# New orders of work on all five engines of a conv gate kernel on eight cores: GpSimd takes 30 of the 64 adds in place of 22, and 57 clock-keeping matmuls stand in place of 151

## The chip, the cores and the metric

The kernel runs on the 8 cores of one Trainium2 chip (two dies of four cores). Every core works on its own 8 of the 64 images, with no exchange. The metric is the device time of the slowest core, in microseconds. Each core has five engines, each with an instruction list of its own that it works off in order: TensorE (PE), VectorE (DVE), ScalarE (ACT), GpSimd (POOL) and SyncE (SP, which here issues the DMA transfers). They meet only in semaphores.

## The reference

`x` is 64 x 256 x 56 x 56 in f32; `W1` is 196 x 3136, `W2` 3136 x 196.

```
g = groupnorm(x, 32 groups of 8 channels)       # mean and variance over 8 x 3136 values, per image
y = mean over the 256 channels of g             # 64 x 3136
y = sigmoid(relu(y @ W1.T) @ W2.T)              # 64 x 3136 gates
y[the 1568 smallest of each image] = 0          # by argsort
out = x + y, broadcast over the 256 channels
```

## The kernel before

**Data.** An image is 3.2 MB in SBUF, 128 partitions of 2 channels. There are six slots, so images 6 and 7 go into the slots of 0 and 1 when these are stored. All images are read once and written once: 25.7 MB each way for a core, and 5 MB of weights and tables. The images are worked on in four pairs (0,1), (2,3), (4,5), (6,7).

**Stages of an image.** PE sums the channels of a group (`sums`, L332, two halves h and two channel sets: four groups of 8 matmul records); ACT copies the sums out (`sum_rows`, L543); PE and ACT make means (`pilot`, `means`); ACT squares the image in four pieces (`square`, L574; images 0 and 1 on DVE, L748); PE, ACT and POOL make variance (`var`, `variance_of`) and the coefficient 1/std (POOL `coefficients`, L673 to L681); PE turns it all into the channel mean of each pixel (`to_pixels`, L377 and L381, fourteen small matmul records and two), and ACT keeps it (`keep_pixels`, L596).

**Stages of a pair.** PE: `first_layer` (L408), `hidden_units` (L415), `second_layer` (L440); ACT: the sigmoid (L616). Then the ranking: DVE counts the gates under a candidate (`count`, L774), PE adds the counts up over the partitions (`totals`, L448, the last one L451), DVE takes three bits of the threshold from it (`narrow_down`, L779 and L784). Ten such steps, and then DVE's `count_ties` and `mask` (L792 to L810) make the masked gates. For exactness the gates are held as three bf16 terms: ACT makes a narrow copy (`split`, L624) and POOL adds it as a correction (`split`, L690), twice a pair; `count_ties` waits for the second one ahead of L799.

**Adds.** Each pair has 16 pieces (8 of an image). PE spreads the gate of a piece to all partitions (`spread`, L474) in one of three PSUM banks. The piece is then added to x either by DVE, from PSUM (L737), or, if it is in `ON_POOL`, copied to SBUF by ACT (`copy_spread`, L635, four buffers) and added by POOL (L700). A spread waits until the bank of three pieces ago is read. A store of some pieces of an image (`store`, L257 to L259) waits until they are added.

**Order.** All orders are lists written out: PE's `run([...])`, ACT's `run([...])`, and the `for task, *args in [...]` of POOL, DVE and SP. Names in PE's: S sums, M0 pilot, M means, V var, X to_pixels, L1, H, L2 the layers, T totals, SP spread, W keep_clock. In ACT's: R sum_rows, U0, U, Q square, V, K keep_pixels, A, E, Z sigmoid, D split, G copy_spread. POOL's: B coefficients, D split, A add. DVE's: C count, ND narrow_down, CT, MK, A. SP's: L and LA load, S store; a load into a slot that was used waits until its stores have landed.

**Keepers.** `keep_clock` (W, L488) issues matmuls of 128 x 512 on constants whose result nobody reads; the lists hold 151 of them.

Of the kernel before, what the change touches and what calls it, by code (L numbers as in the profile page):

```python
# [85 lines left out]
def gate_kernel(nc, x, w1, w1_rest, w2, w2_rest, table, count_table, out):  # L86
# [4 lines left out]
    with ExitStack() as ctx:  # L91
# [213 lines left out]
        def _(pe):  # L305
# [559 lines left out]
```

## Time and profile before

| | |
|---|---|
| median of 3 runs | 191.69 us (191.1 to 192.29) |
| span of the profiled execution, slowest core | 191.4 us (cores 186.0 to 191.4) |
| busy: PE, DVE, ACT, POOL | 144.4, 109.4, 74.1, 59.6 us |
| mean granted clock of the profiled core | 0.812 |
| DMA | 56.80 MB, mean 297 GB/s |
| adds on DVE | 42 of 967 ns, 38.5 us |
| adds on POOL | 22 of 1850 ns, 40.4 us |
| keepers on PE | 145 records, 42.9 us busy |

The page divides the span into 40 slices of 4.8 us; the trace is then asked for stretches of chosen length, for the instructions of an engine in order of time, and for who waited for whom. Times count from the start of the span. The trace has 145 of the 151 keepers. PE's matmuls are pipelined, so the busy time of a group is somewhat more than what it adds.

### The profile page before, as it was taken

To read this page: it belongs to the slowest core of one execution; us is meant where nothing else is said; L and a number is where in the kernel's file an instruction comes from. 1 tells how busy PE (TensorE), PEld (TensorE's weight loads), DVE (VectorE), ACT (ScalarE), POOL (GpSimd) and SP (SyncE) were. 2 spreads that over 40 slices of the span, in tenths; PEclk is the share of its full clock that TensorE was granted. 3 is DMA by queue.
4 is the path that set the end of the run, shared out by engine and by line. 5 is a ranking of instruction groups with operands and counts; after the bars stand their busy time and mean duration, and the time that the engine had idled before them with its cause. 6 is when DMAs were issued, how large, how long until landed. Compare 5 with 4: busy or idle time off the path is not lost.

```text
span 191.4 us, 3337 instructions; the slowest of 8 cores (186.0 to 191.4 us)
## 1 busy us (share of the span) xinstructions
PE 144.4 (75%) x1271; PEld 62.9 (33%) x1271; DVE 109.4 (57%) x284; ACT 74.1 (39%) x173; POOL 59.6 (31%) x60
## 2 busy tenths in 40 slices
PE   0049999998969699999999999999999731147200
PEld 0013454642323422554624452344463110011000
DVE  0049496003657559911546685995686877889400
ACT  2001112013858466846864673697002540013200
POOL 6000010103000436002302025862203989729910
PEclk9999999999999858888679698886978965555555
DMA  5999999999999999997999999999911688089997
GB/s 135 250 303 321 334 353 312 348 301 351 328 326 328 330 321 329 397 367 177 268 327 378 196 323 273 389 356 346 350 67 72 265 338 337 0 341 377 362 349 250
DMA packets 13432, 56.80 MB, mean 297 GB/s; under 512 B 1108, under 2 KB 2644, under 8 KB 13284
## 3 DMA queue, kind: packets, MB, share of 16 engines
q1 hardware_dynamic: 13128, 56.30, 88.1%
q10 hardware_dynamic: 288, 0.29, 0.6%
q8 instruction: 10, 0.16, 0.3%
q14 instruction: 6, 0.05, 0.1%
HBM read 30.90 MB, written 25.69 MB: 296 GB/s over the span
## 4 chain that ended last, share of the span: by engine, by line
PE 46%; DMA 15%; SPq 14%; DVE 10%; POOL 5%; issue 3%; ACT 2%; POOLq 1%; ACTq 0%
DMA xs<-x 15%; SPq L249 11%; PE net_bank L488 9%; PE sums_ps L332 9%; PE spread_ps L474 6%; PE net_bank L408 6%; PE stat_bank L381 5%; PE net_bank L440 5%; DVE marks L774 4%; POOL xs L700 4%; DVE xs L737 2%; SPq L279 2%; PE count_bank L448 2%; DVE count_consts L784 1%; DVE count_consts L779 1%
## 5 line engine op out<-in xcount | busy, mean ns | idle before, releaser
L488 PE MATMUL net_bank<-count_consts 128*128 128x512 f16 x145 | 42.9, 424 | 12.7 <-DMA count_consts<-count_table 12.1
L700 POOL TENSOR_TENSOR xs<-xs,gate_copy 128x784 f32<-128x784 f32 x22 | 40.4, 1850 | 31.8 <-ACT gate_copy L635 31.8
L737 DVE TENSOR_TENSOR xs<-xs,spread_ps 128x784 f32<-128x784 f32 x42 | 38.5, 967 | 10.0 <-PE spread_ps L474 9.8
L574 ACT ACTIVATE marks<-xs,small 128x1568 uint8<-128x1568 f32 x24 | 38.5, 1603 | 0.5
L774 DVE TENSOR_SCALAR_CACHE_REDUCE marks<-gates,count_consts 128x392 uint8<-128x392 f32 x40 | 24.8, 621 | 21.3 <-ACT gates L616 20.0
L332 PE MATMUL sums_ps<-xs,consts 128*32 128x392 f32 x256 | 30.3, 564 | 1.4 <-DMA xs<-x 1.3
L474 PE MATMUL spread_ps<-masks,count_consts 128*128 128x392 bf16 x64 | 21.8, 414 | 6.3 <-DVE masks L810 3.1
L488 PEld LDWEIGHTS net_bank<-count_consts 128*128 128x128 f16 x145 | 13.6, 109 | 29.4 <-DMA count_consts<-count_table 12.1
L748 DVE BATCH_NORM_STATS2 masks<-xs 128x6 f32<-128x392 f32 x32 | 15.2, 552 | 12.0 <-DMA count_consts<-count_table 12.0
L635 ACT COPY gate_copy<-spread_ps 128x392 f32<-128x392 f32 x22 | 10.4, 486 | 28.2 <-PE spread_ps L474 26.0
L779 DVE SCALAR_TENSOR_TENSOR count_consts<-count_bank,count_consts 128x16 int32<-128x16 f32 x40 | 7.0, 174 | 20.6 <-PE count_bank L448 20.5
L543 ACT ACTIVATE group_sums<-sums_ps 128x392 f32<-128x392 f32 x16 | 7.9, 492 | 25.7 <-PE sums_ps L332 25.7
L673 POOL TENSOR_SCALAR small<-small 128x1 f32<-128x1 f32 x6 | 2.1, 355 | 45.0 <-ACT small L585 45.0
L448 PE MATMUL count_bank<-count_consts,small 128*128 128x16 f16 x40 | 7.4, 186 | 10.4 <-DVE marks L774 10.2
L676 POOL TENSOR_TENSOR small<-small,consts 128x1 f32<-128x1 f32 x8 | 5.2, 644 | 29.5 <-ACT small L582 29.0
L474 PEld LDWEIGHTS spread_ps<-masks,count_consts 128*128 128x128 bf16 x64 | 5.6, 107 | 26.6 <-DVE xs L737 16.7
L381 PE MATMUL stat_bank<-small,group_sums 128*128 128x4 f32 (+1 forms) x112 | 14.3, 252 | 0.0
L408 PE MATMUL net_bank<-w_sb,pixels 128*32 128x196 f32 (+1 forms) x224 | 14.3, 407 | 0.0
L381 PEld LDWEIGHTS stat_bank<-small,group_sums 128*128 128x128 f32 (+1 forms) x112 | 13.4, 190 | 0.5
L440 PE MATMUL net_bank<-w_sb,hidden 128*32 128x392 f32 x128 | 13.5, 528 | 0.0
L448 PEld LDWEIGHTS count_bank<-count_consts,small 128*128 128x128 f16 x40 | 4.3, 108 | 20.2 <-DVE marks L774 16.9
L408 PEld LDWEIGHTS net_bank<-w_sb,pixels 128*32 128x32 f32 (+1 forms) x224 | 7.7, 132 | 5.4 <-issue 1.9
(62 smaller groups left out, 110.3 us busy)
## 6 DMA issues: line engine op xcount, KB each, us to landing
xs<-x SPq DMA_DIRECT2D x32, 784.0 KB, 24.3
out<-xs SPq DMA_DIRECT2D x18, 784.0 KB, 12.4
out<-xs SPq DMA_DIRECT2D x5, 1568.0 KB, 6.2
w_sb<-w SPq DMA_DIRECT2D x1, 2352.0 KB, 27.6
out<-xs SPq DMA_DIRECT2D x5, 392.0 KB, 3.4
w_sb<-w SPq DMA_DIRECT2D x2, 784.0 KB, 29.1
out<-xs SPq DMA_DIRECT2D x1, 1176.0 KB, 6.0
w_sb<-w_rest SPq DMA_DIRECT2D x2, 392.0 KB, 29.9
```

The lines of the kernel that those rows point to most:

```text
L249: sp.dma_start(xs[:, n % SLOTS, t2, cols], x_v[n, :, t2, cols]).then_inc(loaded[n % SLOTS][h][t2], 16)
L332: last = t.matmul(sums_ps[32 * q:32 * q + 32, b, 0:PIECE], channel_to_rows, xs[:, n % SLOTS, t2, lo:lo + PIECE], start=t2 == 0, stop=t2 == 1)
L381: last = t.matmul(pixel_ps[0:m, k * QUARTERS:(k + 1) * QUARTERS], group_sums[:, n % 2, lo:lo + m], coef, start=False, stop=k == CHUNKS - 1)
L408: last = t.matmul(parts_ps[32 * q:32 * q + 32, :], pixels[0:m, 2 * c:2 * c + 32], w1_sb[0:m, c, :], start=k == 0, stop=k == CHUNKS - 1)
L440: last = t.matmul(net_ps[32 * q:32 * q + 32, :], hidden[:, u, window:window + 2 * ROWS], w2_sb[:, u, half, q, :], start=c == 0, stop=c == 3)
L448: t.matmul(totals_ps, wide(below, P), row_to_copy, start=True, stop=True).then_inc(totalled, 1)
L474: t.matmul(spread_ps[j % SPREADS][:, 0:PIECE], wide(terms[:, 2 * c + a:2 * c + a + 1], P), upper(masks[:, pair % 2, :]), start=True, stop= ...
L488: t.matmul(bank[:, :], before, before.unsqueeze(1).to_broadcast([P, 4, P]), start=True, stop=True)
L574: sc.activation(unread, xs[:, n % SLOTS, t2, h * CUT:(h + 1) * CUT], ACT.Square, bias=minus_shift[n % 2], accum_out=squares[n % 2][:, j:j ...
L700: nc.gpsimd.tensor_tensor(values, values, gate, ALU.add).then_inc(pool_added, 1)
L737: v.tensor_tensor(values, values, gate, ALU.add).then_inc(added, 1)
L774: v.tensor_scalar(ties, gates[:], value[k], None, ALU.is_lt, ALU.add, accum_out=below).then_inc(counted, 1)
```

## The change

Only the lists and `ON_POOL` change; no helper does.

- `ON_POOL`: per pair 2, 5, 9, 6 pieces on POOL become 3, 12, 10, 5. So 34 adds on DVE in place of 42.
- Keepers: 57 in place of 151.
- SP: the loads of image 5 stand behind the first three stores of image 0.
- DVE: two adds of pair 0 stand inside the ranking of pair 1; three adds of pair 1 (before six) stand ahead of the ranking of pair 2, none inside it, and one behind its mask; six of pair 2 ahead of the last ranking or in it.
- PE, ACT: the statistics of an image, layers, spreads and copies in a new order.

The core of the diff:

```diff
-ON_POOL = ((2, 4), (2, 6, 7, 10, 15), (2, 5, 7, 10, 11, 12, 13, 14, 15), (2, 5, 7, 10, 13, 15))
+ON_POOL = ((2, 4, 6), (0, 2, 4, 6, 7, 8, 9, 10, 11, 12, 13, 14), (1, 3, 5, 7, 9, 10, 11, 13, 14, 15), (2, 5, 8, 11, 14))
...
-            run([(W, 9), (S, 0, 0, 2), (W, 11), (S, 0, 2, 4), (W, 4), (M, 0), (W, 5), (S, 1, 0, 1), (V, 0),
+            run([(W, 7), (S, 0, 0, 2), (W, 3), (S, 0, 2, 3), (W, 6), (S, 0, 3, 4), (W, 1), (M, 0), (W, 2),
```

SP, around the loads of image 5 and the stores of image 0. Before:

```order
L249 DMA xs<-x 128x1568 x16
L259 DMA out<-xs 256x1x784 x4
L249 DMA xs<-x 128x1568 x4
L259 DMA out<-xs 256x1x784 x4
L249 DMA xs<-x 128x1568 x4
```

Now:

```order
L249 DMA xs<-x 128x1568 x12
L259 DMA out<-xs 256x1x784 x3
L249 DMA xs<-x 128x1568 x4
L259 DMA out<-xs 256x1x784
L249 DMA xs<-x 128x1568 x4
```

The sixteen loads of images 2 to 5 are now twelve (2 to 4), three stores of image 0, and the four of image 5.

POOL, from the coefficient of image 7 (three rows) to the end (L690 or L701 are the corrections of the gates of pair 3, except where the text says pair 2; L700 or L711 the adds). Before:

```order
L673 TENSOR_SCALAR small<-small 128x1
L676 TENSOR_TENSOR small<-small,consts 128x1
L681 TENSOR_TENSOR small<-consts,small 128x4
L700 TENSOR_TENSOR xs<-xs,gate_copy 128x2x392 x4
L690 TENSOR_TENSOR masks<-gates,narrow 128x392
L700 TENSOR_TENSOR xs<-xs,gate_copy 128x2x392
L690 TENSOR_TENSOR masks<-masks,narrow 128x392
L700 TENSOR_TENSOR xs<-xs,gate_copy 128x2x392 x10
```

Now, where the first L701 is the second correction of pair 2:

```order
L684 TENSOR_SCALAR small<-small 128x1
L687 TENSOR_TENSOR small<-small,consts 128x1
L692 TENSOR_TENSOR small<-consts,small 128x4
L711 TENSOR_TENSOR xs<-xs,gate_copy 128x2x392
L701 TENSOR_TENSOR masks<-masks,narrow 128x392
L711 TENSOR_TENSOR xs<-xs,gate_copy 128x2x392 x12
L701 TENSOR_TENSOR masks<-gates,narrow 128x392
L711 TENSOR_TENSOR xs<-xs,gate_copy 128x2x392 x2
L701 TENSOR_TENSOR masks<-masks,narrow 128x392
L711 TENSOR_TENSOR xs<-xs,gate_copy 128x2x392 x5
```

Five adds stood between that coefficient and the last correction; now fifteen stand there, and two more corrections.

PE, the end of pair 2's ranking (L448 or L454 the count matmuls) and the first layer of pair 3 (L408 or L414). Before:

```order
L448 MATMUL count_bank<-count_consts,small 128x16
L315 MATMUL stat_bank<-small,consts 32x4 x4
L488 MATMUL net_bank<-count_consts 128x512 x3
L448 MATMUL count_bank<-count_consts,small 128x16
L488 MATMUL net_bank<-count_consts 128x512 x3
L377 MATMUL stat_bank<-small 128x28
L381 MATMUL stat_bank<-small,group_sums 16x4
L381 MATMUL stat_bank<-small,group_sums 128x4 x2
L448 MATMUL count_bank<-count_consts,small 128x16
L381 MATMUL stat_bank<-small,group_sums 128x4 x4
L488 MATMUL net_bank<-count_consts 128x512 x2
L451 MATMUL count_bank<-small,count_consts 128x1
```

Now:

```order
L454 MATMUL count_bank<-count_consts,small 128x16
L480 MATMUL spread_ps_1<-masks,count_consts 128x392
L480 MATMUL spread_ps_2<-masks,count_consts 128x392
L480 MATMUL spread_ps_0<-masks,count_consts 128x392
L480 MATMUL spread_ps_1<-masks,count_consts 128x392
L454 MATMUL count_bank<-count_consts,small 128x16
L383 MATMUL stat_bank<-small 128x28
L387 MATMUL stat_bank<-small,group_sums 16x4
L387 MATMUL stat_bank<-small,group_sums 128x4 x6
L457 MATMUL count_bank<-small,count_consts 128x1
L414 MATMUL net_bank<-w1_sb,pixels 32x196 x28
```

The last four spreads of pair 1 moved into pair 2's ranking, and the keepers left it.

## Rows read from the trace of the kernel before

**Rows 1.** The page: busy tenths in 40 slices, granted clock, DMA.

```profile
PE   0049999998969699999999999999999731147200
PEclk9999999999999858888679698886978965555555
DMA  5999999999999999997999999999911688089997
```

**Rows 2.** Stretches: busy time per engine, then PEclk, DMA share, GB/s.

```profile
86.00:96.00 10.00, 10.00 (x91) 5.13 (x84) 3.56 (x14) 7.33 (x18) 2.87 (x5) 0.75 0.88 225
...
139.00:147.50 8.50, 8.21 (x88) 4.79 (x88) 6.55 (x16) 1.09 (x4) 1.36 (x1) 0.80 0.09 33
...
167.50:190.60 23.10, 7.04 (x16) 1.41 (x16) 10.76 (x13) 2.91 (x6) 10.90 (x6) 0.50 0.95 346
```

**Rows 3.** DVE in order of time: start, duration, instruction, idle before and releaser.

```profile
89.56 0.62 DVE L774 TENSOR_SCALAR_CACHE_REDUCE marks<-gates,count_consts 128x392 uint8<-128x392 f32 x1 [7.33 <-ACT gates L616]
...
111.56 0.57 DVE L810 TENSOR_TENSOR masks<-masks,marks 128x392 f32<-128x392 f32 x1
...
120.35 0.62 DVE L774 TENSOR_SCALAR_CACHE_REDUCE marks<-gates,count_consts 128x392 uint8<-128x392 f32 x1
...
151.54 0.62 DVE L774 TENSOR_SCALAR_CACHE_REDUCE marks<-gates,count_consts 128x392 uint8<-128x392 f32 x1 [0.39 <-ACT gates L616]
...
155.63 0.17 DVE L779 SCALAR_TENSOR_TENSOR count_consts<-count_bank,count_consts 128x16 int32<-128x16 f32 x1 [0.29 <-PE count_bank L448]
...
166.38 0.62 DVE L799 SCALAR_TENSOR_TENSOR masks<-gates,count_consts,masks 128x392 f32<-128x392 f32 x1
...
168.78 0.57 DVE L810 TENSOR_TENSOR masks<-masks,marks 128x392 f32<-128x392 f32 x1
```

**Rows 4.** SP's issues of stores in order of time.

```profile
70.08 2.50 SPq L259 DMA_DIRECT2D out<-xs  x2
...
166.28 0.53 SPq L259 DMA_DIRECT2D out<-xs  x1
```

**Rows 5.** POOL in order of time.

```profile
62.98 1.24 POOL L676 TENSOR_TENSOR small<-small,consts 128x1 f32<-128x1 f32 x1
64.31 0.23 POOL L681 TENSOR_TENSOR small<-consts,small 128x4 f32<-128x4 f32 x1
...
75.69 0.56 POOL L676 TENSOR_TENSOR small<-small,consts 128x1 f32<-128x1 f32 x1
...
158.07 0.93 POOL L690 TENSOR_TENSOR masks<-masks,narrow 128x392 f32<-128x392 f32 x1 [1.12 <-ACT narrow L624]
158.96 7.21 POOL L700 TENSOR_TENSOR xs<-xs,gate_copy 128x784 f32<-128x784 f32 x4
```

**Rows 6.** Stretches, keepers (L488) alone: PE, PEld, PEclk, DMA share, GB/s.

```profile
66.00:90.00 24.00, 1.78 (x4) 0.51 (x4) 0.76 0.96 323
90.00:112.00 22.00, 8.08 (x24) 2.46 (x24) 0.77 1.00 292
112.00:144.00 32.00, 11.00 (x35) 3.33 (x35) 0.81 0.86 295
```

**Rows 7.** Who waited for whom: us in total, times, longest.

```profile
DVE count_consts L779 <- PE count_bank L448: 20.5, 36, 2.0
```

**Rows 8.** PE in order of time.

```profile
41.16 2.85 PE L440 MATMUL net_bank<-w_sb,hidden 128*32 128x392 f32 x32
...
57.06 0.87 PE L332 MATMUL sums_ps<-xs,consts 128*32 128x392 f32 x8 [1.26 <-DMA xs<-x]
...
61.85 0.18 PE L451 MATMUL count_bank<-small,count_consts 128*128 128x1 f16 x1 [0.21 <-DVE marks L792]
...
68.98 1.53 PE L332 MATMUL sums_ps<-xs,consts 128*32 128x392 f32 x8
...
140.52 4.34 PE L408 MATMUL net_bank<-w_sb,pixels 16*32 16x196 f32 x56
144.80 0.69 PE L474 MATMUL spread_ps<-masks,count_consts 128*128 128x392 bf16 x3
```

More of the change, by code:

```diff
@@ new lines, in _ @@
+                 (Z, 2), (D, 2, 0), (R, 7, 0), (G, 1, 6), (G, 1, 7), (U0, 7), (G, 1, 8),
+                 (Q, 7, 0, 2), (R, 7, 1), (V, 6), (Q, 7, 2, 3), (U, 7), (G, 1, 9),
+                 (Q, 7, 3, 4), (K, 6), (V, 7), (G, 1, 10), (G, 1, 11), (G, 1, 12), (G, 1, 13),
+                 (D, 2, 1), (G, 1, 14), (K, 7), (A, 3), (E, 3), (G, 2, 1), (G, 2, 3),
+                 (G, 2, 5), (Z, 3), (G, 2, 7), (G, 2, 9), (G, 2, 10), (G, 2, 11), (G, 2, 13),
+                 (G, 2, 14), (D, 3, 0), (D, 3, 1), (G, 2, 15), (G, 3, 2), (G, 3, 5),
@@ L660, in _ @@
+                 (G, 3, 8), (G, 3, 11), (G, 3, 14)])
         @block.gpsimd
@@ L828, in _ @@
[L828 to L832 removed]
+                               (ND, 0, 0), (C, 0, 1), (ND, 0, 1), (C, 0, 2),
@@ new lines, in _ @@
+                               (ND, 0, 2), (C, 0, 3), (ND, 0, 3), (C, 0, 4),
+                               (ND, 0, 4), (C, 0, 5), (ND, 0, 5), (C, 0, 6),
+                               (ND, 0, 6), (C, 0, 7), (ND, 0, 7), (C, 0, 8),
+                               (ND, 0, 8), (C, 0, 9), (ND, 0, 9), (CT, 0),
+                               (MK, 0), (A, 0, 0), (A, 0, 1), (A, 0, 3),
+                               (A, 0, 5), (A, 0, 7), (A, 0, 8), (A, 0, 9),
+                               (A, 0, 10), (A, 0, 11), (A, 0, 12), (A, 0, 13),
@@ new lines, in _ @@
+                               (C, 1, 0), (ND, 1, 0), (C, 1, 1), (ND, 1, 1),
+                               (C, 1, 2), (ND, 1, 2), (C, 1, 3), (A, 0, 14),
+                               (ND, 1, 3), (C, 1, 4), (A, 0, 15), (ND, 1, 4),
+                               (C, 1, 5), (ND, 1, 5), (C, 1, 6), (ND, 1, 6),
+                               (C, 1, 7), (ND, 1, 7), (C, 1, 8), (ND, 1, 8),
+                               (C, 1, 9), (ND, 1, 9), (CT, 1), (MK, 1),
+                               (A, 1, 1), (A, 1, 3), (A, 1, 5), (C, 2, 0),
@@ new lines, in _ @@
+                               (ND, 2, 0), (C, 2, 1), (ND, 2, 1), (C, 2, 2),
+                               (ND, 2, 2), (C, 2, 3), (ND, 2, 3), (C, 2, 4),
+                               (ND, 2, 4), (C, 2, 5), (ND, 2, 5), (C, 2, 6),
+                               (ND, 2, 6), (C, 2, 7), (ND, 2, 7), (C, 2, 8),
+                               (ND, 2, 8), (C, 2, 9), (ND, 2, 9), (CT, 2),
+                               (MK, 2), (A, 1, 15), (A, 2, 0), (A, 2, 2),
+                               (A, 2, 4), (A, 2, 6), (A, 2, 8), (C, 3, 0),
@@ new lines, in _ @@
+                               (ND, 3, 0), (C, 3, 1), (ND, 3, 1), (C, 3, 2),
+                               (ND, 3, 2), (C, 3, 3), (ND, 3, 3), (C, 3, 4),
+                               (A, 2, 12), (ND, 3, 4), (C, 3, 5), (ND, 3, 5),
+                               (C, 3, 6), (ND, 3, 6), (C, 3, 7), (ND, 3, 7),
+                               (C, 3, 8), (ND, 3, 8), (C, 3, 9), (ND, 3, 9),
+                               (CT, 3), (MK, 3), (A, 3, 0), (A, 3, 1),
+                               (A, 3, 3), (A, 3, 4), (A, 3, 6), (A, 3, 7),
@@ L833, in _ @@
+                               (A, 3, 9), (A, 3, 10), (A, 3, 12), (A, 3, 13),
+                               (A, 3, 15)]:
                 task(*args)
```

126 lines of the change are left out of this document (58 added, 68 removed).

## The prediction

> **What bounds the kernel now.** I read the slices of the span first. The DMA engines are full until about 139 us, nearly idle for two slices, thin once more before 169, and full to the end; TensorE (PE) is full from 66 to 150 us, and its granted clock is down in many slices [rows 1]. The stretches give the size: DMA share 0.09 for the 8.5 us from 139, and 0.95 from 167.5 to the end [rows 2]. So the question is what is late when DMA is idle. Next I read the end backwards. The last pair's mask is done at 168.78 + 0.57 = 169.35 [rows 3]; the span ends at 191.4, 22.05 us later, in which the last 8 MB go out at 346 GB/s [rows 2]. In that tail is also half an image of pair 2: its store goes out at 166.28, when GpSimd (POOL) is done with its adds (158.96 + 7.21) [rows 4, 5]. Two chains thus end together at 166 to 169: ranking on VectorE (DVE), and adds on POOL. The third reading is how the last ranking got so late. It starts at 151.54 and takes 17.8 us to its mask; its steps wait 0.29 each for PE, the least there is [rows 3]. Ahead of it everyone waits for PE: it is busy without a break from 66 to 144, and of these 78 us 20.9 are clock-keeping matmuls (1.78 + 8.08 + 11.00) [rows 6]. DVE waited 20.5 us in 36 times for the count matmul [rows 7], where 36 x 0.29 = 10.4 is the least; the other 10 are PE being elsewhere. The ranking of pair 1 took 22.6 us to its mask (89.56 to 112.13), 4.8 more than the last one [rows 3].
>
> **The change, step by step.** I follow the new lists with these durations, and carry the time by which a milestone comes earlier.
>
> *Pair 0.* The coefficient of image 2 (64.31) and the pixel matmuls behind it come after the last count matmul at 61.85 [rows 5, 8]. In the new order ScalarE makes the variance of image 2 right behind its last square, before any square of image 3, and the ranking has 6 keepers inside in place of about 30. I get the last count matmul at 58.2, held by the load of image 3 (PE waits for that until 57.06 [rows 8]), and the pixel matmuls at 59 where they were at 64.6. From there to the gates of pair 1 PE is full in both orders, with 4 keepers before (1.78 us) [rows 6] and none after. So the ranking of pair 1 starts at 83.8 in place of 89.56 [rows 3], **5.8 earlier**.
>
> *Pair 1.* After, two adds, two pixel groups and five groups of sums are still between the steps, but 3 keepers in place of 24: I take 20.6 for the 22.6 us. Mask at 104.4 against 112.13, **7.7 earlier**. The ranking of pair 2 started 8.2 us behind that mask (120.35) [rows 3]; in the new ScalarE list two squares of 1.6 us stand ahead of the sigmoid, but no add delays DVE: 9.1, so 113.5, **6.9 earlier**.
>
> *POOL.* 30 adds in place of 22, at 7.21 / 4 = 1.80 [rows 5]: 14.4 us more. Before, POOL idles between pairs; after, it has twelve adds of pair 1 and ten of pair 2, and the last correction of pair 3's gates, on which DVE's mask of pair 3 waits, is behind all of them. The coefficient of image 7 has to wait for its variance: I put that 14.4 us into the ranking of pair 2, at 127.9. Behind it on POOL are 1.2 for the coefficient, fifteen adds of 1.80 and three corrections of 0.93 [rows 5], 31.0 in all, and 0.4 for the handover: 159.3. From the last correction to the mask it is 169.35 - 166.38 = 3.0 us [rows 3]: **162.3** by this chain.
>
> *Ranking chain.* By the same reckoning the mask of pair 2 is at 134.2, 20.7 behind the start of its ranking, if nothing is in its way. Something may be: four DVE operations there read two operands from SBUF (0.57 to 0.62 each, and a scan) [rows 3], and POOL now adds without a pause. The row of before that bears on it: POOL's power operation took 1.24 while DVE made the mask of pair 0, and 0.56 elsewhere [rows 5]. Bounds: nothing, or a wait for a whole add of 1.80 each time, 7.2. I take the middle, 3.6: mask at 137.8. Then 6.7 us from its first spread to the last ranking (144.80 to 151.54) [rows 8, 3] and 17.8 for that: 144.5 and **162.3** too. The first layer of pair 3 (4.34 us [rows 8]) lies under the mask.
>
> The Trainium skill (SBUF — State Buffer, Who interferes with whom) says that a VectorE instruction with two SBUF inputs and a GpSimd instruction that reads SBUF exclude each other, and whichever came first blocks the other fully. The doubled power operation agrees. By the rule in its worst form the 7.2 us are paid in full and the last mask is at 165.9.
>
> *SyncE.* The loads of image 5 are moved behind three stores of image 0, which wait for its adds. Images 0 to 4 and the weights are 20.9 MB; at the 323 GB/s of 66 to 90 [rows 6] they are on the chip at about 67. The first store, issued at 70.08 before [rows 4], I get at 64 to 65, so the DMA engines do not run dry; and the stores of image 0 no longer stand behind image 5, which removes part of the thin stretch 86 to 96 (share 0.88, 225 GB/s) [rows 2]. Image 7 should land some 5 us sooner. If it lands as before, the ranking of pair 2, which has its sums between the count matmuls, loses up to 3.5. I take 1.
>
> *Keepers.* 94 fewer. What the ranking waited for them is counted above. What they leave behind is the clock, which fell in many slices in spite of them [rows 1]. Eight sum matmuls took 1.53 at 68.98, at a grant of 0.5, and 0.87 at the full clock [rows 8]. I take the present mixture for the layers.
>
> **Sum.** Last mask: 162.3 by both chains, plus 1 for image 7, 163.3, against 169.35. The tail stays 22.05: 6.4 MB of pair 3 behind the half image of pair 2; the eleven DVE and five POOL adds (before ten and six) end well within it. 185.4 as a span, 6.0 less than 191.4. The median of the runs before is 0.3 above that span: **185.7**.
>
> **Rivals.**
> 1. *POOL blocks DVE at the mask of pair 2* in full: 165.9 + 1 + 22.05 + 0.3 = 189.3. For: POOL's list has no gap there. Against: an alternation need not lose a whole add each time.
> 2. *The loads bind.* DMA was full until 138 whatever the engines did. If image 7 lands when it did, 2.5 more than I counted: 188.2; if also the engines run dry for 3 us ahead of the first store, 191.
> 3. *The lower clock costs, PE keeps up.* A second layer took 2.85 at the full clock; at the half, by the sums, 2.85 x 1.53 / 0.87 = 5.0, 2.2 more [rows 8]. In pairs 0 to 2 that is +6 on the ranking of pair 2, and both chains carry it: 191.7, no change.
> 4. *Slower: PE becomes the bound through the lower clock.* PE's 78 us without keepers are 57, at a mean grant of about 0.79 [rows 6]. All of it stretched to 0.5 is 90 us, 12 more than now. This decides once the ranking of pair 2 starts past 123 (before 120.35), as then POOL's 46 us from there to its last correction end past 169. Price: 194 to 200. For: the last six slices have the clock at 0.5 [rows 1], without keepers, and the first layer of pair 3 ran at 4.34. Against: much of the work is tiny matmuls that the clock hardly touches.
>
> **Chances.** My sum 0.45, with a range of its own of 182 to 188.5; rival 1 0.14; rival 2 0.13; rival 3 0.14; rival 4 0.14. A measurement tells about 1% from no change, so the marks are 189.8 and 193.6. Faster: my sum, rival 1 and half of rival 2, 0.65; within 1%: the rest of rival 2 and rival 3, 0.21; slower 0.14. Below my sum: no wait at the mask of pair 2, image 7 in time, and the variance of image 7 some 3 us sooner give 181. The range 181 to 193.5 leaves out rival 4 and a little below.
>
> **What would show it.** Right: DVE's last ranking starts at 144 to 146; POOL's last correction ends near 160 with no gap of over 1 us since 128; the idle stretch of DMA at 139 is gone, with smaller ones between 120 and 158 in its place; last mask at 162 to 165. Wrong: the sums of image 7 wait for DMA past 122 (rival 2); mask operations of pair 2 with gaps of 1.8 ahead of them (rival 1); eight sum matmuls at 1.5 and second layers of 5 us throughout (rivals 3 and 4); a tail other than 22 us.

## The result, and the profile after

The changed kernel is slower: 205.07 us median of 5 runs (203.13 to 205.29) against 191.43 us for the kernel before (5 runs, 191.1 to 192.29), a ratio of 1.068 [1.063, 1.074]. The prediction said 185.7, range 181 to 193.5, and gave slower 0.14.

In every run whose profiled execution has its own time beside it, that time is 1.8 us above the longest span; for the changed kernel it was 203.13, with a span of 201.3. The span of before (191.4) is thus from an execution of about 193.2, longer than any of its five times, and my "0.3 between span and median" was an accident of that one execution. The changed kernel's profile is that of its shortest execution, so the two profiles are 9.9 us apart where the medians are 13.6 apart. The executions fall in two states, a faster and a slower one: a ratio is taken from the faster alone and a time in us is the median of all, so that the cost of one and the same edit can differ by up to 2 us between them.

The page of the changed kernel, against [rows 1]:

```profile
span 201.3 us, 3165 instructions; the slowest of 8 cores (196.7 to 201.3 us)
...
PE   0079798998787899997768994999986863137300
...
POOL 6000100100301147101203064685994899909700
PEclk9999958559969559799958789655555797555555
DMA  5999999999999529999999999994072966578997
```

Three things differ. The clock is down from the sixth slice, 25 us into the span, where before had it full for the first 13 slices (62 us; in the stretch 62 to 66 it is 1.00 too). DMA has a hole at 68 to 75, ahead of the first store, where before was full. And the hole at 139 is not gone: slices 28 and 29 (136 to 146) are down to 4 and 0, and slice 31 (151 to 156) to 2. All eight cores are slower (196.7 to 201.3, before 186.0 to 191.4).

Stretches of the changed kernel, core 2 (columns as in [rows 2]):

```profile
15.00:25.00 10.00, 8.65 (x84) 3.58 (x76) 7.73 (x18) 1.58 (x7) 0.76 (x2) 1.00 1.02 336
25.00:30.00 5.00, 5.00 (x33) 2.71 (x35) 4.96 (x12) 0.56 (x2) 0.00 (x0) 0.50 1.03 336
35.00:45.00 10.00, 9.27 (x75) 5.73 (x73) 0.00 (x0) 0.50 (x3) 0.75 (x2) 0.51 0.99 340
68.00:75.50 7.50, 7.39 (x51) 3.25 (x54) 3.80 (x4) 4.96 (x12) 2.09 (x2) 0.50 0.25 100
...
136.00:146.00 10.00, 9.51 (x54) 7.06 (x54) 6.60 (x21) 4.34 (x12) 7.61 (x8) 0.50 0.22 73
179.60:200.50 20.90, 6.51 (x15) 1.06 (x13) 9.79 (x11) 2.43 (x5) 9.11 (x5) 0.50 0.92 317
```

The same first two stretches of before read 10.00 and 5.00 busy with the clock at 1.00 in both. The 8.65 of 10 us are the missing keepers: PE now has gaps, and at 25 us the grant falls to the lower of its two levels (1.2 GHz of 2.4) and stays there until 45, but for a part of 30 to 35. What that does to the statistics of image 1 and the layers of pair 0, on PE in order of time:

```profile
24.33 2.45 PE L387 MATMUL stat_bank<-small,group_sums 128*16 128x4 f32 x14
26.71 5.32 PE L338 MATMUL sums_ps<-xs,consts 128*32 128x392 f32 x32
...
36.60 2.87 PE L387 MATMUL stat_bank<-small,group_sums 128*16 128x4 f32 x14
39.74 4.95 PE L414 MATMUL net_bank<-w_sb,pixels 16*32 16x196 f32 x56 [0.27 <-ACT pixels L603]
```

Before, the same operations of image 1 and pair 0:

```profile
34.78 1.64 PE L381 MATMUL stat_bank<-small,group_sums 128*16 128x4 f32 x14
36.28 0.59 PE L488 MATMUL net_bank<-count_consts 128*128 128x512 f16 x2
36.80 2.66 PE L408 MATMUL net_bank<-w_sb,pixels 16*32 16x196 f32 x56
```

The fourteen small matmuls, which I had called hardly touched by the clock, go from 1.64 to 2.87, the first layer from 2.66 to 4.95. VectorE of the changed kernel then shows how far each milestone moved (the answer to [rows 3]):

```profile
49.60 0.62 DVE L790 TENSOR_SCALAR_CACHE_REDUCE marks<-gates,count_consts 128x392 uint8<-128x392 f32 x1 [15.15 <-ACT gates L623]
...
92.11 0.62 DVE L790 TENSOR_SCALAR_CACHE_REDUCE marks<-gates,count_consts 128x392 uint8<-128x392 f32 x1 [3.13 <-ACT gates L623]
...
126.48 0.17 DVE L795 SCALAR_TENSOR_TENSOR count_consts<-count_bank,count_consts 128x16 int32<-128x16 f32 x1 [2.73 <-PE count_bank L454]
...
143.67 2.20 DVE L815 SCALAR_TENSOR_TENSOR masks<-gates,count_consts,masks 128x392 f32<-128x392 f32 x1
...
145.97 2.45 DVE L823 TENSOR_TENSOR_SCAN ranks<-marks,small 128x392 int16<-128x392 uint8 x1
148.46 2.04 DVE L825 SCALAR_TENSOR_TENSOR marks<-ranks,marks 128x392 uint8<-128x392 int16 x1
150.53 2.08 DVE L826 TENSOR_TENSOR masks<-masks,marks 128x392 f32<-128x392 f32 x1
161.08 0.62 DVE L790 TENSOR_SCALAR_CACHE_REDUCE marks<-gates,count_consts 128x392 uint8<-128x392 f32 x1 [0.39 <-ACT gates L623]
...
178.43 0.57 DVE L826 TENSOR_TENSOR masks<-masks,marks 128x392 f32<-128x392 f32 x1
```

| milestone | before | forecast | changed |
|---|---|---|---|
| ranking 0 starts | 44.60 | (not moved) | 49.60 |
| last count matmul of pair 0 starts | 61.85 | 58.2 | 64.75 |
| ranking 1 starts | 89.56 | 83.8 | 92.11 |
| mask 1 done | 112.13 | 104.4 | 114.89 |
| ranking 2 starts | 120.35 | 113.5 | 123.12 |
| mask 2 done | 143.6 | 137.8 | 152.61 |
| last ranking starts | 151.54 | 144.5 | 161.08 |
| last mask done | 169.35 | 163.3 | 179.00 |

(Ranking 0 and mask 0 are those of pair 0, and so on; the last ones are pair 3's.) The first ranking starts 5.0 us late; after it the milestones run 2.5 to 3 us late up to the ranking of pair 2, which starts past the 123 us at which rival 4 decides, and 6.8 more are lost between it and the last ranking. The table compares the slowest core of each profile. The medians over the eight cores tell the same with larger steps, as the slowest core of before is itself 4 us behind its median core: first ranking 4.9 late (44.68, 49.56), ranking 2 5.3 (117.62, 122.91), last ranking 11.0 (147.42, 158.38), last mask 11.1 (165.19, 176.31).

The wait of 2.73 at the first count of ranking 2 is one for data. Two groups of sums of image 7 stand ahead of that count matmul on PE, and each waits for its load:

```profile
122.77 0.86 PE L338 MATMUL sums_ps<-xs,consts 128*32 128x392 f32 x8 [0.91 <-DMA xs<-x]
125.46 0.87 PE L338 MATMUL sums_ps<-xs,consts 128*32 128x392 f32 x8 [1.83 <-DMA xs<-x]
```

This is the sign of rival 2, sums of image 7 that wait for DMA past 122.

The four mask operations are 6 of the 6.8 us: 8.77 in all against 2.8, beside GpSimd's adds, which also slow down:

```profile
143.49 8.70 POOL L711 TENSOR_TENSOR xs<-xs,gate_copy 128x784 f32<-128x784 f32 x4
154.86 5.49 POOL L711 TENSOR_TENSOR xs<-xs,gate_copy 128x784 f32<-128x784 f32 x3 [2.67 <-ACT gate_copy L642]
161.50 9.04 POOL L711 TENSOR_TENSOR xs<-xs,gate_copy 128x784 f32<-128x784 f32 x5 [1.16 <-ACT gate_copy L642]
...
174.98 0.93 POOL L701 TENSOR_TENSOR masks<-masks,narrow 128x392 f32<-128x392 f32 x1
```

Each add is 2.17 in the clash, 1.81 later. The last correction ends at 175.91 and DVE's L815 starts at 176.05: the two chains do end together, some 16 us later than forecast (159.3 for the correction). SyncE's list, the changed kernel first and then before (the first row of each is the first stores):

```profile
73.02 4.71 SPq L259 DMA_DIRECT2D out<-xs  x3
77.78 3.42 SPq L249 DMA_DIRECT2D xs<-x  x4
81.50 0.54 SPq L259 DMA_DIRECT2D out<-xs  x1
82.08 18.16 SPq L249 DMA_DIRECT2D xs<-x  x4
```

```profile
70.08 5.66 SPq L259 DMA_DIRECT2D out<-xs  x4
86.11 5.03 SPq L249 DMA_DIRECT2D xs<-x  x4
```

The four loads of image 5 are issued at 77.78, the last store of image 0 at 81.50, behind them, and the loads of image 6 are through only at 100.24 (before 91.14). I had the first store at 64 to 65 and image 7 some 5 us sooner; its loads are issued at 114.66, 6.8 later than before (107.83).

### The profile page after: what moved, and what is told of

Same layout as the page of the kernel before. It is cut to its first block, busy times and chain, and to the rows that moved or that the text cites. A ratio compares the mean times of both kernels' runs of the same rounds, so it can differ in the third digit from the quotient of the medians.

```text
span 201.3 us, 3165 instructions; the slowest of 8 cores (196.7 to 201.3 us)
## 1 busy us (share of the span) xinstructions
PE 141.4 (70%) x1177; PEld 63.6 (32%) x1177; DVE 109.3 (54%) x276; ACT 77.3 (38%) x181; POOL 74.9 (37%) x68
## 4 chain that ended last, share of the span: by engine, by line
PE 31%; DMA 26%; DVE 15%; issue 10%; POOL 6%; ACT 5%; POOLq 1%; SPq 1%; ACTq 0%; DVEq 0%
DMA out<-xs 16%; PE sums_ps L338 6%; DMA xs<-x 5%; DMA count_consts<-count_table 5%; PE net_bank L494 5%; PE spread_ps L480 5%; PE stat_bank L387 4%; DVE marks L790 4%; POOL xs L711 4%; PE net_bank L446 3%; PE net_bank L414 2%; ACT marks L581 2%; DVE ranks L823 2%; PE count_bank L454 1%; DVE xs L753 1%
## 5 line engine op out<-in xcount | busy, mean ns | idle before, releaser
L711 POOL TENSOR_TENSOR xs<-xs,gate_copy 128x784 f32<-128x784 f32 x30 | 56.2, 1898 | 27.3 <-ACT gate_copy L642 27.2
L753 DVE TENSOR_TENSOR xs<-xs,spread_ps 128x784 f32<-128x784 f32 x34 | 31.3, 967 | 16.9 <-PE spread_ps L480 16.9
L338 PE MATMUL sums_ps<-xs,consts 128*32 128x392 f32 x256 | 34.9, 644 | 5.9 <-DMA xs<-x 5.9
L790 DVE TENSOR_SCALAR_CACHE_REDUCE marks<-gates,count_consts 128x392 uint8<-128x392 f32 x40 | 24.8, 621 | 23.0 <-ACT gates L623 21.7
L494 PE MATMUL net_bank<-count_consts 128*128 128x512 f16 x57 | 19.7, 457 | 12.8 <-DMA count_consts<-count_table 11.5
L642 ACT COPY gate_copy<-spread_ps 128x392 f32<-128x392 f32 x30 | 13.9, 487 | 21.8 <-PE spread_ps L480 20.9
L387 PE MATMUL stat_bank<-small,group_sums 128*128 128x4 f32 (+1 forms) x112 | 18.8, 294 | 0.0
L414 PE MATMUL net_bank<-w_sb,pixels 128*32 128x196 f32 (+1 forms) x224 | 18.3, 501 | 0.8 <-ACT pixels L603 0.8
L795 DVE SCALAR_TENSOR_TENSOR count_consts<-count_bank,count_consts 128x16 int32<-128x16 f32 x40 | 7.0, 175 | 21.1 <-PE count_bank L454 21.1
L387 PEld LDWEIGHTS stat_bank<-small,group_sums 128*128 128x128 f32 (+1 forms) x112 | 18.0, 248 | 0.5
L454 PE MATMUL count_bank<-count_consts,small 128*128 128x16 f16 x40 | 7.6, 190 | 11.0 <-DVE marks L790 10.8
L454 PEld LDWEIGHTS count_bank<-count_consts,small 128*128 128x128 f16 x40 | 4.3, 107 | 31.5 <-DVE marks L790 28.8
L701 POOL TENSOR_TENSOR masks<-gates,narrow 128x392 f32<-128x392 f32 x4 | 3.7, 929 | 27.9 <-ACT narrow L631 27.9
L414 PEld LDWEIGHTS net_bank<-w_sb,pixels 128*32 128x32 f32 (+1 forms) x224 | 9.3, 159 | 7.6 <-issue 1.8
```

Of the source, the lines that this page charges most:

```text
L338: last = t.matmul(sums_ps[32 * q:32 * q + 32, b, 0:PIECE], channel_to_rows, xs[:, n % SLOTS, t2, lo:lo + PIECE], start=t2 == 0, stop=t2 == 1)
L387: last = t.matmul(pixel_ps[0:m, k * QUARTERS:(k + 1) * QUARTERS], group_sums[:, n % 2, lo:lo + m], coef, start=False, stop=k == CHUNKS - 1)
L414: last = t.matmul(parts_ps[32 * q:32 * q + 32, :], pixels[0:m, 2 * c:2 * c + 32], w1_sb[0:m, c, :], start=k == 0, stop=k == CHUNKS - 1)
L454: t.matmul(totals_ps, wide(below, P), row_to_copy, start=True, stop=True).then_inc(totalled, 1)
L494: t.matmul(bank[:, :], before, before.unsqueeze(1).to_broadcast([P, 4, P]), start=True, stop=True)
L711: nc.gpsimd.tensor_tensor(values, values, gate, ALU.add).then_inc(pool_added, 1)
```

## The experiments

Three differences were suspected: the keepers that are gone ahead of the first ranking, SyncE's order, and GpSimd's longer list. The rival for each was that it is only a symptom of the lower clock or costs nothing. A ratio is to the kernel before on the same chip.

### Three parts undone, one by one and together

a1 has TensorE's list of before up to L2(0), a2 SyncE's list of before, a3 both:

```diff
 a1
-  (V, 0), (W, 3), (X, 0, 0, 7), (S, 1, 0, 4), (W, 1), (M, 1), (W, 2), (V, 1),
+  (S, 1, 1, 2), (W, 3), (X, 0, 0, 7), (W, 2), (S, 1, 2, 4), (W, 5), (M, 1), (W, 7), (V, 1),
...
 a2
-  (L, 4, 0), (L, 4, 1), (S, 0, 0, 2), (S, 0, 2, 4), (S, 0, 4, 6), (L, 5, 0), (L, 5, 1), (S, 0, 6, 8),
+  (L, 4, 0), (L, 4, 1), (L, 5, 0), (L, 5, 1), (S, 0, 0, 2), (S, 0, 2, 4), (S, 0, 4, 6), (S, 0, 6, 8),
```

> The changed kernel with TensorE's list up to the second layer of pair 0 taken from the kernel before (64 keepers there in place of 31); all else as changed. Clock theory (the early keepers held the full clock, and the 5.0 us by which the first ranking starts late, 49.6 against 44.6, are lost there): the first ranking starts at 44 to 45, the first store at 66 to 68, the dry stretch of DMA shrinks from 7 to 2 us, and the time falls by 5 to 8, from 205 to 197 to 200. Queue theory (the moved loads of image 5 set the time): DMA is dry all the same until the first stores, gain under 3. Port theory (GpSimd's adds against VectorE's masks): no change behind 140, gain under 2.

> The changed kernel with SyncE's list of the kernel before (the loads of image 5 ahead of all stores). Queue theory: no dry stretch at 68 to 75, image 7 lands 7 us sooner, as before the change, and the time falls by 5 to 8, to 197 to 200. Clock theory: the first ranking still starts at 49.6, and the stores are as late; gain under 3. Port theory: gain under 2.

> Both together: the early part of TensorE's list and SyncE's list of before. If the two losses are one chain (late first adds make the queue run dry), it gains about what the better one of them does alone, 6 to 8: 197 to 199. If they add up, 10 to 13: 192 to 195, as before the change. What is left above 191.4 is then for the mask of pair 2, whose operations took 9.9 us with gaps in place of 3.2.

| run | us | ratio to before |
|---|---|---|
| changed | 205.07 | 1.068 [1.063, 1.074] |
| a1 | 199.27 (198.68 to 199.67) | 1.043 [1.035, 1.050] |
| a2 | 201.51 (200.29 to 204.05) | 1.051 [1.038, 1.064] |
| a3 | 196.15 (195.57 to 197.56) | 1.028 [1.019, 1.037] |

5.8 and 3.6 are given back alone, 8.9 together: nearly the sum. a1 came as its clock theory said; a2 gave more than its clock theory and less than its queue theory, and a3 lies between its two cases. In a1 the first ranking starts at 44.94. In a2 the loads are back ahead of the stores and DMA is full up to 85 us, though the first store is issued later still, at 77.43.

```profile
DMA  5999999999999999949999998840165946579997
```

### The same parts done alone, on the kernel before

b1 has TensorE's list of the changed kernel up to L2(0), b2 its SyncE list; these are the two edits above the other way round. b3 has none of the 87 keepers behind L2(0), b4 53 of them, and b5 is b1, b2 and b3 together (31 keepers in all).

```diff
 b3
-  (T, 0, 0), (S, 2, 0, 2), (T, 0, 1), (W, 1), (M0, 2), (T, 0, 2), (W, 5), (T, 0, 3),
+  (T, 0, 0), (S, 2, 0, 2), (T, 0, 1), (M0, 2), (T, 0, 2), (T, 0, 3),
...
 b4
+  (T, 0, 0), (S, 2, 0, 2), (T, 0, 1), (W, 1), (M0, 2), (T, 0, 2), (W, 3), (T, 0, 3),
```

> The kernel before with TensorE's list up to the second layer of pair 0 taken from the changed kernel (31 keepers there in place of 64), all else as before. Clock theory: the granted clock falls to 0.5 at 25 to 45, the first ranking starts at 49 to 53 in place of 44.6, and, since DMA has the loads of image 5 to do meanwhile, part of that is absorbed: +3 to +6, 194 to 197. Rival (the keepers before cost more than they hold, my forecast's step): 44.6 or earlier, 190 to 191.5.

> The kernel before with the loads of image 5 behind the first three stores of image 0, as in the change, and nothing else. Queue theory: DMA is dry from about 68 until the first store at 70 to 72, and the last store of image 0 lands behind image 5 and half of image 6, so that the second half of image 6 and image 7 come some 5 us later: +3 to +5, 194 to 196. Rival (my forecast's step): the queue does not run dry and image 7 is early: 189 to 191.5.

> The kernel before without the 87 keepers behind the second layer of pair 0; the early 64 stay. If the later keepers only cost (my forecast's step), the rankings of pairs 0 to 2 get shorter by their waits for TensorE and it gains 2 to 5: 187 to 189. If they hold the clock for sums, pixel groups and layers that are on the path, the grant falls under 0.75, eight sums take 1.5, and it loses 2 to 5: 193 to 196. No change if both cancel.

> The kernel before with the 87 keepers behind pair 0's count matmuls thinned to about half (117 in all). With all it took 191.3, with none of the late ones 194.5. Theory 'each late keeper holds a bit of clock': about 193 us. Rival 'few are enough': 191 to 191.8 us.

> The kernel before with three things of the changed kernel and nothing else: its SyncE list, its TensorE list up to pair 0's count matmuls, and no late keepers (31 keepers in all). Alone they cost 7.2, 4.1 and 3.2 us. Theory 'they add up and the rest of the new lists nets nothing': 203 to 206 us, as the changed kernel's 205. Rival 'they share a cause, and the rest of the lists costs as well': 198 to 201 us.

| run | us | ratio to before |
|---|---|---|
| b1 | 198.46 (195.98 to 199.95) | 1.047 [1.031, 1.063] |
| b2 | 195.42 (195.07 to 196.5) | 1.027 [1.015, 1.039] |
| b3 | 194.48 (192.9 to 194.89) | 1.020 [1.010, 1.031] |
| b4 | 191.0 (190.33 to 192.32) | 0.998 [0.994, 1.001] |
| b5 | 201.61 (199.97 to 202.69) | 1.055 [1.049, 1.061] |

Alone they cost 7.2, 4.1 and 3.2, together 10.3 (by their ratios 9.0, 5.2 and 3.8, together 10.5): less than their sum, against what I expected of b5, and 3.5 short of the changed kernel (2.5 by the ratios, whose intervals don't touch). So the change has a fourth cost. b1 lies above its expected range. The late keepers: VectorE waits less for its counts without them (16.6 us in place of the 20.5 in [rows 7]), as I had reckoned, yet the kernel is slower; the granted clock of 90 to 112 goes from 0.77 to 0.61. Here are before's and b3's stretches (before's is [rows 6] with all instructions):

```profile
90.00:112.00 22.00, 21.81 (x199) 10.80 (x202) 13.20 (x51) 15.22 (x32) 3.69 (x8) 0.77 1.00 292
```

```profile
90.00:112.00 22.00, 18.21 (x171) 10.35 (x167) 13.74 (x51) 15.69 (x35) 3.92 (x8) 0.61 0.93 294
```

Half of them (b4) holds as much clock as all: 0.77 there too. In b2, at the full clock of before up to 65 us, DMA falls to a share of 0.52 for 7 us (before has 0.99 there), so the hole is SyncE's order and not the lower clock's:

```profile
65.00:72.00 7.00, 6.64 (x46) 3.81 (x47) 2.66 (x4) 2.05 (x6) 1.53 (x2) 0.59 0.52 193
```

### The early keepers: their number or the order around them

```diff
 c1: before's order, 31 keepers up to L2(0)
-  (W, 9), (S, 0, 0, 2), (W, 11), (S, 0, 2, 4), (W, 4), (M, 0), (W, 5), (S, 1, 0, 1), (V, 0),
+  (W, 7), (S, 0, 0, 2), (W, 9), (S, 0, 2, 4), (W, 1), (M, 0), (W, 2), (S, 1, 0, 1), (V, 0),
...
 c2: the changed order, 64 keepers up to L2(0)
+  (W, 9), (S, 0, 0, 2), (W, 4), (S, 0, 2, 3), (W, 7), (S, 0, 3, 4), (W, 4), (M, 0), (W, 5),
+  (V, 0), (W, 3), (X, 0, 0, 7), (S, 1, 0, 4), (W, 7), (M, 1), (W, 7), (V, 1), (W, 5), ...
```

> The kernel before in its own order, with the 64 keepers up to pair 0's count matmuls thinned to 31, placed as in the changed kernel. The changed list there (other order, 31 keepers) cost 7.2 us. Theory 'the missing keepers cost it, through the clock': 196 to 200 us, ranking 0 starting past 48 on the slowest core, and cores that differ by several us. Rival 'the new order of the sums costs it': 191 to 193 us, ranking 0 at 45.

> The kernel before with the changed kernel's order up to pair 0's count matmuls, but 64 keepers there, as before. Theory 'the missing keepers cost it': 190.5 to 192.5 us, ranking 0 at 44 to 46. Rival 'the order costs it': 196 us or more.

c1 took 193.75 (193.57 to 194.32), 1.017 [1.010, 1.025]: 2.4 us. c2 took 192.54 (191.22 to 194.72) against 191.35, from which alone nothing can be told. c1 lies between its two theories. Neither is near b1's 7.2. The traces tell the two edits apart better than the times, by the distance from the end of DVE's last statistics of image 1 to the start of the first ranking. It is 13.8 us on all cores of before (one has 15.4). The new order with 64 keepers (c2) takes 14.4 (one core 16.0), the old order with 31 (c1) 15.3 to 18.0, and the new order with 31 (b1) 17.0 to 22.3. So the order costs 0.6 by itself, the missing keepers 1.5 to 4.2, and both together more than the sum. That this is because the new order has all four groups of sums of image 1 in one block (5.32 us at the lower clock) ahead of its means is likely, but no run has that block alone.

The eight cores of c1 show the mechanism, as their data arrive at about the same time. The last statistics end between 29.3 and 30.3; from there four cores take 15.3 and four 17.8 to 18.0. PE of a core of the first kind (core 3), then of the second (core 1):

```profile
33.03 2.87 PE L381 MATMUL stat_bank<-small,group_sums 128*16 128x4 f32 x14
36.17 4.27 PE L408 MATMUL net_bank<-w_sb,pixels 16*32 16x196 f32 x56 [0.27 <-ACT pixels L596]
41.80 2.84 PE L440 MATMUL net_bank<-w_sb,hidden 128*32 128x392 f32 x32 [0.29 <-ACT hidden L608]
```

```profile
33.03 2.87 PE L381 MATMUL stat_bank<-small,group_sums 128*16 128x4 f32 x14
36.17 4.95 PE L408 MATMUL net_bank<-w_sb,pixels 16*32 16x196 f32 x56 [0.27 <-ACT pixels L596]
42.89 4.10 PE L440 MATMUL net_bank<-w_sb,hidden 128*32 128x392 f32 x32 [0.29 <-ACT hidden L608]
```

Up to the first layer they are the same to the hundredth; on core 3 the clock comes back inside it and the second layer runs at the 2.85 that it has in before, on core 1 it is back only in the second layer or behind it. The second layer starts 1.1 later there and takes 1.3 more: these are the 2.4 us between 45.24 and 47.60. In a1 this distance is 13.8 on all eight cores, in b1 it takes the values 17.0, 18.5, 19.6 and 22.2 to 22.3, in the changed kernel 17.0 to 22.2. What the early keepers buy is thus mostly on the slow cores, and the metric is the slowest: in b1 the last mask of the median core is done at 166.17 (before 165.19), that of the slowest at 175.45 (before 169.35). They are no guarantee: core 3 of c3, with all 64 of them and PE busy without a break from 15 to 35 us, has a clock of 0.66 from 35 to 45, a first layer of 4.96, and takes 17.0.

### GpSimd: its clash with the mask, and its 30 adds

In the changed kernel GpSimd adds without a pause while VectorE makes mask 2. a4 makes it wait there until the mask is done; a5 is a3 with the same hold.

```diff
                 _, pooled = adds_before(pair, i)
+                if (pair, i) == (1, 11):
+                    pool.wait_ge(masked_made, 3)
                 pool.wait_ge(copied, pooled + 1)
```

> The changed kernel, in which GpSimd waits for the mask of pair 2 before its add (1, 11), so that none of its adds runs beside that mask. Port theory: the four operations of the mask fall from 2.20, 2.45, 2.04 and 2.08 us to 0.62, 1.04, 0.57 and 0.57, the mask is done 6 us sooner, and the last ranking starts 5 us sooner; but GpSimd loses about 3 us and its last correction, which ended at 175.9 just ahead of the last mask, comes later or equal, so the time changes by -2 to +3. Without contention the durations stay at 2 and the time rises by 3.

> The changed kernel with TensorE's early list and SyncE's list of before and with GpSimd held until the mask of pair 2 (a3 and a4 together). The ranking chain gains 6 on a3, but the last correction on GpSimd stands behind its 30 adds and 3 to 4 us of holding, so that the last mask waits for it: 193.5 to 196 against 196.15 of a3. If the mask of pair 2 alone were what is left of the loss, it would be 190 to 192.

a4 took 202.84 (201.73 to 206.38), a5 194.85 (193.67 to 195.43): 2.2 and 1.3 us, neither of them clear of noise (ratios 1.063 [1.051, 1.076] and 1.023 [1.013, 1.033]). What the hold does is clear in the trace. In a4 the mask operations are back at 0.61, 1.03, 0.57 and 0.57, and the last ranking starts 4.5 sooner (156.57). But the last mask now waits for the correction that stands behind GpSimd's adds:

```profile
174.69 0.63 DVE L817 SCALAR_TENSOR_TENSOR masks<-gates,count_consts,masks 128x392 f32<-128x392 f32 x1 [2.61 <-POOL masks L701]
```

a5 has the same wait, 2.61. So GpSimd's list was the other chain, as long as the ranking chain, and holding it back helps only until it binds. a6 therefore gives two of its adds, (1,14) and (2,14), back to VectorE (28 in place of 30), on top of a5. a7 is a6 with two keepers more behind each of the count matmuls of pairs 0 to 2, which makes 150. c3 is a7 with the 30 adds and without the hold. c4 puts these 60 keepers alone into the changed kernel.

```diff
-ON_POOL = (..., (0, 2, 4, 6, 7, 8, 9, 10, 11, 12, 13, 14), (1, 3, 5, 7, 9, 10, 11, 13, 14, 15), ...)
+ON_POOL = (..., (0, 2, 4, 6, 7, 8, 9, 10, 11, 12, 13), (1, 3, 5, 7, 9, 10, 11, 13, 15), ...)
...
-  (T, 0, 1), (S, 2, 0, 1), (T, 0, 2), (S, 2, 1, 2),
+  (T, 0, 1), (W, 2), (S, 2, 0, 1), (T, 0, 2), (W, 2), (S, 2, 1, 2),
```

> The changed kernel with the old SyncE list, the old TensorE list up to pair 0's count matmuls, GpSimd held at mask 2, and two of its adds, (1,14) and (2,14), given back to VectorE (28 adds on GpSimd). With 30 adds this kernel took 194.85, and the last mask waited 2.6 us for GpSimd's last correction. Theory 'GpSimd's list binds there': two adds of 1.8 are 3.6 us off its chain, of which 2.6 can be used, so 191 to 193 us, and the wait before the last mask is gone; VectorE's two adds of about 0.9 lie in its waits for TensorE. Rival 'VectorE and TensorE end just behind it': under 1 us is gained, 194 to 195.5 us, with the wait now for a count or a gate.

> The same with two keepers more behind each count matmul of pairs 0 to 2 (150 keepers in all, as many as the kernel before to one). Taking the late keepers out of the kernel before cost it 3.2 us. Theory 'the keepers among the rankings hold TensorE's clock': 2 to 3 us faster than the same kernel with 90 keepers, about 189 to 191 us, and a mean granted clock above its by 0.03 or more. Rival 'a keeper between two counts delays the next matmul as much as the clock gives': within 1 us of it.

> The changed kernel with the old SyncE list, the old early TensorE list and two keepers more behind each count matmul of pairs 0 to 2 (150 keepers), with its 30 adds on GpSimd and no hold at mask 2. The kernel with 28 adds and the hold takes 190.8. Theory 'GpSimd's list and its clash at mask 2 cost 3 to 4 us however fast the clock is': 193.5 to 195 us, mask 2's operations at 2.0 to 2.5 us. Rival 'with the clock back they are hidden': 190.5 to 192 us.

> The changed kernel and nothing else than two keepers more behind each count matmul of pairs 0 to 2 (117 in all). Theory 'late keepers are worth about 3 us, as on the kernel before': 200.5 to 203 us. Rival 'they are worth nothing where the first ranking is already late and loads bind': 204 to 206 us.

| run | us | ratio to before |
|---|---|---|
| a6 | 192.2 (191.21 to 193.07) | 1.006 [1.003, 1.010] |
| a7 | 190.79 (190.35 to 191.76) | 0.999 [0.997, 1.002] |
| c3 | 194.82 (194.61 to 195.01) | 1.022 [1.015, 1.030] |
| c4 | 202.62 (201.66 to 205.24) | 1.064 [1.053, 1.075] |

Two adds are worth 2.6, just the wait of 2.6 that was there, and in a6 that wait is gone. 60 late keepers are worth 1.4 (a6 to a7, clear of noise), 1.3 (a3 to c3) and about 2.4 in c4, where the ranges overlap. And at c3's clock, as full as that of before (0.84 to 0.87 a core), the 30 adds without the hold still cost 4.0 (c3 to a7): the fourth cost is there at the full clock too. Two adds fewer without the hold was not tried, so the 4.0 are those of both together. Mask 2 in c3:

```profile
134.92 2.21 DVE L809 SCALAR_TENSOR_TENSOR masks<-gates,count_consts,masks 128x392 f32<-128x392 f32 x1
137.23 2.44 DVE L817 TENSOR_TENSOR_SCAN ranks<-marks,small 128x392 int16<-128x392 uint8 x1
139.70 2.02 DVE L819 SCALAR_TENSOR_TENSOR marks<-ranks,marks 128x392 uint8<-128x392 int16 x1
141.75 2.08 DVE L820 TENSOR_TENSOR masks<-masks,marks 128x392 f32<-128x392 f32 x1
```

**The bill.** In the order in which the parts were undone: early TensorE list 5.8, SyncE's list 3.1 (a1 to a3), late keepers 1.3 (a3 to c3), GpSimd 4.0 (c3 to a7). That is 14.3, where the kernel is slower by 13.6; by the ratios 4.9, 2.9, 1.0 and 4.4, or 13.2 of 13.0. Each part's size depends on what was undone before it, and those of 1.0 to 3.1 are near the noise. What is left of the new lists, a7, is 190.79, and can't be told from before; nor can b4. No version that ran beats the kernel before by more than the measurement can tell.

## Why the prediction was wrong

**Right.** The two chains end together (DVE's L815 0.14 behind GpSimd's last correction), and the tail is 22.3 where I carried 22.05. That late keepers hold up the ranking was read rightly: without them the waits for counts shrink (b3), though 23 stood inside pair 0's ranking and not "about 30". In the changed kernel the waits did not shrink all the same (21.1 for 20.5), and 2.7 of them are the wait for image 7. GpSimd's chain behind the coefficient of image 7 took 36.3 for my 31.0: 1.7 more in the adds, and two waits for ScalarE's copies (2.67 and 1.16) for which I had no term.

**The step that failed first: "Keepers. 94 fewer. [...] I take the present mixture for the layers."** Pair 0's first ranking is not in my sum at all; I started to count at pair 0's last count matmul, although 33 of the 94 keepers that go stand ahead of that ranking, at the one place where [rows 1] show the clock full for 13 slices. The ranking starts 5.0 late in place of unmoved, and the early list is 5.8 us of the result (a1), 7.2 alone (b1). The rows to price it were in my hands: at 0.5 the eight sums take 1.53 for 0.87 [rows 8]; I used that ratio for rivals 3 and 4 only, and for pairs 0 to 2 as a lump. "Much of the work is tiny matmuls that the clock hardly touches" holds for a lone count matmul (0.18 at the full clock, 0.17 to 0.22 at the lower one), but not for the fourteen in a row (1.64 to 2.87). That the clock "fell in many slices in spite of them" was read rightly off [rows 1], but says nothing of how much further it would fall without them.

The Trainium skill (TensorE: Matmul & The Clock Gate, The HAM clock gate) says that the gate has a half and a full setting, and that it is opened by how busy the engine has been, the throttled one being the default. The granted clock here agrees: 1.00 up to 25 us and 0.50 behind a stretch with 8.65 us busy of 10. Core 3 of c3 does not: its PE is busy without a break from 15 to 35 us, and the clock of the next 10 is 0.66 all the same.

**The second: "the first store [...] I get at 64 to 65, so the DMA engines do not run dry", and "the stores of image 0 no longer stand behind image 5".** The first is 4.5 to 5.5 us off even with the early clock given back: a1 issues it at 69.46, and b2, in the old order of TensorE, at 71.36, with DMA down to 0.52 from 65 to 72. The loads of images 0 to 4 end there, as I had worked out, but ahead of that store stand the mask of pair 0 (done at 65.1 before), two spreads and two adds. My 64 to 65 rested on a last count matmul at 58.2; it starts at 61.50 in a1. Loads that wait for nothing had filled that gap in the kernel before; moved behind a store, they wait for it. The second ignored that the fourth store of image 0, on which the loads of image 6 wait, is now behind image 5: it is issued at 81.50, and the last load of image 6 9.1 later than before. Measured cost 3.1 to 4.1 (2.9 to 5.2 by the ratios), where my sum had 1 for image 7, which I expected some 5 us sooner, and a rival had 2.5 to 5.

**The third, a size: 3.6 for mask 2.** The four operations lost 6.0, rival 1's mechanism nearly at its full 7.2. GpSimd's adds lost 0.36 each in turn (2.17 for 1.80), so both waited. It looks as if they took turns, an instruction each, which the durations suggest and no run shows. The Trainium skill (SBUF — State Buffer, Who interferes with whom) states the exclusive lock with the first one blocking the other fully; the durations of 2.0 to 2.45 fit a wait of 1.4 to 1.6 for each of VectorE's operations, somewhat less than a whole add. Between ends far apart I took the middle, where the only row on it (the power operation doubled) was one in which the wait was paid.

**Of the forecast gain** less than half is there once these are undone. In a7, the ranking of pair 1 starts at 87.67, mask 1 is done at 108.03, the ranking of pair 2 starts at 116.28, the last ranking at 147.01 and the last mask is done at 166.87: on the slowest cores 1.9, 4.1, 4.1, 4.5 and 2.5 earlier than before, where I had 5.8, 7.7, 6.9, 7.0 and 6.0. By the medians over the eight cores it is 1.0, 1.9, 1.5, 2.1 and 0.3. So the new order of sums and adds does what I said in direction, at less than half the size, and little of it is left at the last mask; and a7 has as many keepers as before but one, which I had counted as gone. My sum was built on the one slowest core of an execution that was itself long.

**Chances.** Rival 4, the only one that said slower, came true in outline: the ranking of pair 2 starts past 123 (123.12), and many groups of eight sums take 1.5, though not all of them, and the second layers of pairs 0 and 1 take 2.85 and 2.84, not 5. Its price of 194 to 200 was short by 5, as it had only one of four costs. The signs of rivals 1 and 2 came as well (rival 1's as longer operations, not as gaps ahead of them). I had put the rivals side by side, each with its own time, when they add.

## What to carry to other kernels

Treat clock-keeping matmuls as work that is done, and price their removal at the lower clock for everything that follows on the path, above all ahead of the first dependent chain, where nothing else hides it: there 33 of them cost 2.4 to 7.2 us here, depending on the order around them, while of 87 later ones 34 could go for nothing and all of them cost 3.2. A load that waits for nothing should not be moved behind a store that waits for computation, when the load is what keeps the queue full. Where an engine's list loses its gaps, look for what of another engine happened to lie in them, and let rivals that can be true together add up. Read the milestones of all cores, and of more than one execution, before a sum is built on them: the slowest core of one long execution was 4 us behind the median core here.

## What the runs showed of the hardware

- The lower clock does not last equally long on all cores. Eight cores with the same instructions start the first ranking between 45.24 and 47.96 in c1 (their statistics end within 1.0 us) and between 46.70 and 53.82 in b1 (within 2.3 us). In c1 the step between the two kinds of core is set by the operation inside which the clock came back. A TensorE that never pauses does not rule the lower clock out either (core 3 of c3, above).
- VectorE and GpSimd, at work on SBUF at the same time, both lose: four mask operations go from 2.8 to 8.8 us in sum and GpSimd's add from 1.80 to 2.17. Even L812, a VectorE operation with one tensor operand and a per-partition scalar, takes 0.97 beside GpSimd's correction of 142.60 to 143.53 (and 1.12 beside an add in a7), and 0.42 elsewhere (L796 before), while the counting operation (L790) stays at 0.62 beside adds:

```profile
142.78 0.97 DVE L812 TENSOR_SCALAR marks<-gates,count_consts 128x392 uint8<-128x392 f32 x1
```

```profile
61.78 0.42 DVE L796 TENSOR_SCALAR marks<-gates,count_consts 128x392 uint8<-128x392 f32 x1
```
